# Ones beside the values for the softmax denominators, and first-layer inverse slots turned by DMA

**Trace summary.** One profiled execution on the slowest core, in us unless ns is written; L12 is line 12 of the kernel. 1 busy time (PEld: TensorE's weight loads), 2 busy tenths in 40 slices (PEclk: granted clock), 3 DMA queues, 4 the chain that ended last, 5 costly groups with the idle time before them and its releaser, 6 DMA issues.

```text
span 1268.3 us, 36893 instructions
## 1 busy us (share of the span) xinstructions
PE 1107.3 (87%) x14528; PEld 793.9 (63%) x14528; DVE 906.1 (71%) x1818; ACT 797.2 (63%) x1467; POOL 595.0 (47%) x1213
## 2 busy tenths in 40 slices
PE   5768899999999999999989989986878877998991
PEld 1113576676677677677677677775545444798990
DVE  4865789998899999899977877884457566251232
ACT  3756888888998898897876766753334333332330
POOL 2434467667567667667655755654010005004404
PEclk9878999999999999999999999997699888998996
DMA  7012222222222212222223222412001104398982
GB/s 248 1 43 69 54 72 54 55 68 60 52 66 54 58 48 77 53 56 71 54 48 90 54 63 63 71 33 31 8 14 22 30 7 140 113 301 272 337 291 54
DMA packets 131662, 106.33 MB, mean 84 GB/s; under 512 B 60113, under 2 KB 119377, under 8 KB 131233
## 3 DMA queue, kind: packets, MB, share of 16 engines
q1 hardware_dynamic: 129440, 99.76, 27.9%
q0 software_dynamic: 2048, 4.20, 1.0%
HBM read 84.06 MB, written 15.73 MB: 79 GB/s over the span
## 4 chain that ended last, share of the span: by engine, by line
PE 51%; DVE 22%; issue 11%; POOL 6%; ACT 5%; DMA 2%; SPq 2%; DVEq 0%; POOLq 0%; ACTq 0%
PE bank L1052 6%; PE pair L732 5%; DVE vc L1499 4%; PE bank L1006 3%; PE bank L1059 3%; DVE AM L1569 3%; PE pair L696 3%; DVE kc L1499 3%; PE bank L834 2%; PE bank L784 2%; POOL xs L2007 2%; PE bank L879 2%; PE pair L850 2%; PE bank L773 2%; PE bank L826 2%
## 5 line engine op out<-in xcount | busy, mean ns | idle before, releaser
L1953 POOL TENSOR_TENSOR SU<-SU 128x14 f32<-128x14 f32 (+6 forms) x448 | 161.5, 360 | 34.9
L1957 POOL TENSOR_TENSOR SU<-SU 128x14 f32<-128x14 f32 (+6 forms) x448 | 147.5, 329 | 35.1
L1499 DVE SCALAR_TENSOR_TENSOR vc<-vy,conv,vc 128x512 f32<-128x512 f32 x192 | 152.2, 793 | 13.9 <-ACT vc L1194 13.5
L1499 DVE SCALAR_TENSOR_TENSOR kc<-ky,conv,kc 128x512 f32<-128x512 f32 x162 | 126.9, 808 | 10.7 <-ACT kc L1168 9.8
L2033 POOL TENSOR_TENSOR RR<-RR,nh 128x8 f32<-128x8 f32 x32 | 65.2, 2036 | 138.6 <-DVE RR L1641 138.5
L1839 DVE TENSOR_TENSOR vy<-bank,vc 128x512 f32<-128x512 f32 x46 | 31.8, 692 | 98.7 <-PE bank L1052 97.5
L732 PE MATMUL pair<-SM,KQ 64*128 64x128 f32 (+1 forms) x512 | 74.8, 369 | 18.1 <-DVE AM L1569 14.1
L1929 POOL TENSOR_TENSOR st<-st,nh 128x4 f32<-128x4 f32 x16 | 19.0, 1186 | 120.0 <-DVE st L1475 111.2
L696 PE MATMUL pair<-xnT,WQ 128*128 128x512 f32 x128 | 74.3, 663 | 0.2 <-DVE SM L1518 0.2
L664 PE MATMUL pair<-xnT,WQ 128*128 128x512 f32 x128 | 72.7, 653 | 1.5 <-ACT xnT L1156 0.8
L1802 DVE TENSOR_REDUCE SM<-pair 128x4 f32<-128x1024 f32 x32 | 39.1, 1222 | 41.5 <-PE pair L964 40.5
(11 more groups left out here) (315 smaller groups left out, 3190.6 us busy)
## 6 DMA issues: line engine op xcount, KB each, us to landing
AM<-in_wex_dram SPq DMA_DIRECT2D x32, 768.0 KB, 5.5
SM<-dscr SPq DMA_DIRECT2D x58, 256.0 KB, 3.7
V<-in_wex_dram SPq DMA_DIRECT2D x14, 768.0 KB, 5.0
et<-dscr SPq DMA_DIRECT2D x38, 256.0 KB, 3.7
SM<-fscr SPq DMA_DIRECT2D x64, 128.0 KB, 3.0
scratch<-AM SPq DMA_DIRECT2D x128, 48.0 KB, 1.8
SU<-scratch SPq DMA_DIRECT2D x256, 15.5 KB
xs<-idle SPq DMA_DIRECT2D x2, 1472.0 KB, 9.2
```

What stands on the lines that cost most here:

```text
L1499: e.scalar_tensor_tensor(c, y[:, :, k:k + 256], conv[:, ct, k:k + 1], c, ALU.mult, ALU.add).then_inc(s_c, 1)
L1953: e.tensor_tensor(tmp[:, 0:k, 0:15 - k], sub[:, 0:k, k:k + 1].to_broadcast([128, k, 15 - k]), sub[:, k:k + 1, k + 1:16].to_broadcast([128, ...
L1957: e.tensor_tensor(sub[:, 0:k, k + 1:16], sub[:, 0:k, k + 1:16], tmp[:, 0:k, 0:15 - k], ALU.subtract).then_inc(s_su, 1)
```

**Timings so far.**

| what | value |
|---|---|
| time, median of 3 (lowest to highest) | 1298.65 us (1297.44 to 1306.99) |
| span of the profiled execution | 1268.3 us |
| busy share of the span: PE, DVE, ACT, POOL | 87%, 71%, 63%, 47% |
| of 400 to 500 us: PE, DVE, ACT, POOL busy | 96.87, 94.25, 85.05, 66.36 us |
| granted clock of TensorE, 400 to 500 us | 1.00 |
| GpSimd's substitutions, first start to last start | 115.1 to 856.2 us |
| attention, values and sums (L1006), first and last start | 943.6 to 1103.3 us |

**Reference program.**

```python
# block 1: per head, over time t
S = a_t * (S - b_t * k_t (k_t . S)) + k_t v_t
o_t = q_t . S                      # then RMS norm, and Wo
# block 2
x = x + layernorm(x) @ sign(W).T
# block 3
att = einsum('bsgmd,btgd->bgmst', q, k) / scale
att = softmax(where(causal, -inf, att), axis=-1)
ctx = einsum('bgmst,btgd->bsgmd', att, v)
# block 4: 8 experts, the top 2 for each token
x = x + moe(layernorm(x))
```

**Patch.** Attention: the values' stationary tiles carry ones in columns that held zeros, 16 columns from the values, so that the matmuls of `pv` leave sums in the other half of each 32 rows; the matmuls of `sum` go. ScalarE copies one half of the bank twice with masks, VectorE combines both halves, swaps the sums by a shuffle, inverts and multiplies. First layer: the products of both heads are one instruction (the PSUM banks are paired otherwise for that), the slots go from SU through DRAM into Y0 by DMA (`turned`), `inv_turn` and `inv_y0` go, `inv_w0` becomes two masked copies of ScalarE, `inv_p1` takes half the width, and GpSimd scales the next keys and clears half of Y0 within the substitution.

```diff
-        bank = [D2[i // 2][:, 512 * (i % 2):512 * (i % 2) + 512] for i in range(4)]
+        bank = [D2[i % 2][:, 512 * (i // 2):512 * (i // 2) + 512] for i in range(4)]
...
             def blocks(n, new):
...
                 if n:
-                    e.wait_ge(s_i0, 3 * n - 2)
+                    e.wait_ge(l_y0, 128 * n)
...
+            def turned(n):
+                e.wait_ge(s_su, NSU * n + NSU)
+                if n:
+                    e.wait_ge(l_y0, 128 * n)
+                for a in range(4):
+                    e.dma_start(yscr[a], sub[32 * a:32 * a + 16, :, :]).then_inc(l_yw, 16)
+                e.wait_ge(l_yw, 64 * n + 64)
+                for a in range(4):
+                    for h in range(2):
+                        e.dma_start(Y0[32 * a + 16 * h:32 * a + 16 * h + 16, :, 16 * h:16 * h + 16],
+                                    yscr[a, 8 * h:8 * h + 8].rearrange("j r t -> r j t")).then_inc(l_y0, 16)
...
                 if n + 1 < NN: exponents(n + 1)
+                if n: turned(n - 1)
                 blocks(n, new and n + 1 < NN)
...
-            def values(kind, ch, q, c):
+            def values(ch, q, c):
...
                     for m in range(4):
+                        o = 256 * (m // 2) + 128 * c
                         for g in range(4):
...
-                                           ONESM[:, m, :] if kind == "sum" else VZ[q % 2][:, 2 * ch + t, m, g, :],
+                            ins = e.matmul(bank[5][32 * g:32 * g + 32, o:o + 128], VZ[q % 2][:, 2 * ch + t, m, g, :],
...
+            def inv_w0(n):                                          # ScalarE
+                e.wait_ge(s_iy, 2 * n + 1)
+                if n:
+                    e.wait_ge(s_yfd, n)
+                e.activation(YP[:, :, 0:32], Y0[:, :, :], ACT.Copy, scale=minus_even32)
+                e.activation(YP[:, :, 32:64], Y0[:, :, :], ACT.Copy, scale=minus_odd32).then_inc(s_w0, 1)
...
+                elif kind == "ctx":                                 # ScalarE
...
+                    e.activation(SV, bank[5][:, 256:512], ACT.Copy, scale=even16).then_inc(s_cs, 1)
+                    e.activation(VM, bank[5][:, 256:512], ACT.Copy, scale=odd16).then_inc(s_cs, 1)
...
-            def am(n, i):                                           # VectorE
+            def am(n, part):
...
+                G = D2[1][:, :].rearrange("p (h c) -> p h c", h=GH)
+                E = ER[q % 5]
...
-            def inv_turn(n):
...
-            def inv_y0(n):
...
             def inv_x0(n):
-                e.wait_ge(s_i0, 3 * n + 2)
+                e.wait_ge(l_y0, 128 * n + 128)
                 e.transpose(X0[:, :, :], Y0[:, :, :]).then_inc(s_ix, 1)
...
             def inv_p1(n):
                 e.wait_ge(s_ia, 2 * n + 2)
-                e.tensor_tensor(PP[:, :, :], wide(bank[4]), lmask[:, :].unsqueeze(1).to_broadcast([128, NJ, 64]), ALU.mult).then_inc(s_ip, 1)
+                e.tensor_scalar(PP[:, :, 0:32], wide(bank[4])[:, :, 0:32], odd32, None, ALU.mult).then_inc(s_ip, 1)
...
                 elif kind == "ctx":                                 # VectorE
...
-                    e.reciprocal(RC[ch], bank[5][:, 256:512]).then_inc(s_dc, 1)
...
+                    e.scalar_tensor_tensor(RC[ch], bank[5][:, 0:256], odd16, SV, ALU.mult, ALU.add).then_inc(s_dc, 1)
...
+                    e.scalar_tensor_tensor(CT[ch], bank[5][:, 0:256], even16, VM, ALU.mult, ALU.add).then_inc(s_dc, 1)
...
+                    e.stream_shuffle(RC[ch], RC[ch], SWAP).then_inc(s_dc, 1)
...
+                    e.reciprocal(RC[ch], RC[ch]).then_inc(s_dc, 1)
...
+                    e.tensor_tensor(CT[ch], CT[ch], RC[ch], ALU.mult).then_inc(s_dc, 1)
...
-            def substitute(n, late):                                # GpSimd
+            def substitute(n, key):
...
                 for k in range(14, 0, -1):
-                    if late and k == 11:
+                    if k == 11 and n + 1 < NN:
                         scaled(n + 1)
+                    if k == 9 and key is not None:
+                        norm(key)
+                    if k == 7:
+                        if n:
+                            e.wait_ge(s_w0, n)
+                        c += 1
+                        e.memset(Y0[:, :, 16:32], 0.0).then_inc(s_su, 1)
...
+            def ones_beside(i):
+                for m in range(4):
+                    o = (8 * m + 16) % 32
+                    ins = e.memset(VZ[i][:, :, m, :, o:o + 8], 1.0)
+                ins.then_inc(s_one, 1)
...
-                if g + 1 < NN and not late: scaled(g + 1)
```

More of the change, by code:

```diff
@@ L82, in program @@
         PP0 = sb("PP0", [128, NJ, 32])
-        bmask = sb("bmask", [128, 97])
-        mask16, mask32, odd16 = bmask[:, 0:32], bmask[:, 32:96], bmask[:, 96:97]
+        bmask = sb("bmask", [128, 5])
+        odd16, even16, odd32, minus_even32, minus_odd32 = (bmask[:, k:k + 1] for k in range(5))
         idle = sb("idle", [128, 512], BF16)
@@ L142, in program @@
         CT = [Uf[:, 512 * i + 256:512 * i + 512] for i in range(2)]
+        VM, SV = SU[:, 0:256], SU[:, 256:512]
+        SWAP = [(k + 16) % 32 for k in range(32)]
+        NDC = 5
         XE = [a.rearrange("p (t n) -> p t n", t=8) for a in (etf, qbf)]
@@ L163, in program @@
         IW = [PPf[:, 312 + NS * i:312 + NS * i + NS].bitcast(U32) for i in range(2)]
-        (l_x, l_id, l_wq, l_cv, l_wab, l_gate, l_mask, l_wo) = (
-            sem(f"l_{n}") for n in ("x", "id", "wq", "cv", "wab", "gate", "mask", "wo"))
+        (l_x, l_id, l_wq, l_cv, l_wab, l_mask, l_wo) = (
+            sem(f"l_{n}") for n in ("x", "id", "wq", "cv", "wab", "mask", "wo"))
         l_aw, l_zero, l_rep = sem("l_aw"), sem("l_zero"), [sem(f"l_rep{q}") for q in range(NP)]
         s_out = sem("s_out")
-        s_set, s_zero, s_gexp = sem("s_set"), sem("s_zero"), sem("s_gexp")
+        s_set, s_zero, s_once = sem("s_set"), sem("s_zero"), sem("s_once")
         s_nst, s_nvar, s_nrs, s_nxn, s_ntr, s_nxT = (
@@ L187, in program @@
         s_fb, s_fd = [sem("s_fb0"), sem("s_fb1")], [sem(f"s_fd{i}") for i in range(3)]
-        s_bi, s_su, s_i0, s_iy, s_ix, s_ia, s_ip, s_ib, s_ic, s_in, s_id, s_yfd, s_yfo, s_yfc = (
-            sem(f"s_{n}") for n in ("bi", "su", "i0", "iy", "ix", "ia", "ip", "ib", "ic", "in", "id", "yfd", "yfo", "yfc"))
+        s_bi, s_su, s_iy, s_ix, s_ia, s_ip, s_ib, s_ic, s_in, s_id, s_yfd, s_yfo, s_yfc = (
+            sem(f"s_{n}") for n in ("bi", "su", "iy", "ix", "ia", "ip", "ib", "ic", "in", "id", "yfd", "yfo", "yfc"))
+        l_yw, l_y0, s_w0 = sem("l_yw"), sem("l_y0"), sem("s_w0")
         s_bo = [sem(f"s_bo{a}") for a in range(4)]
@@ L195, in program @@
             sem(f"s_{n}") for n in ("o", "ot", "ms", "mt", "r1", "r2", "wo", "x"))
-        s_sgn, s_sgp, s_sgx = sem("s_sgn"), sem("s_sgp"), sem("s_sgx")
+        s_sgp, s_sgx = sem("s_sgp"), sem("s_sgx")
         s_one = sem("s_one")
@@ L201, in program @@
         s_un, s_em = [sem("s_un0"), sem("s_un1")], [sem("s_em0"), sem("s_em1")]
-        s_tp, s_cm, s_ct, s_cq, l_mx, s_sm, s_dc, s_eo, s_xa = (
-            sem(n) for n in ("s_tp", "s_cm", "s_ct", "s_cq", "l_mx", "s_sm", "s_dc", "s_eo", "s_xa"))
+        s_tp, s_cm, s_ct, s_cq, l_mx, s_sm, s_cs, s_dc, s_eo, s_xa = (
+            sem(n) for n in ("s_tp", "s_cm", "s_ct", "s_cq", "l_mx", "s_sm", "s_cs", "s_dc", "s_eo", "s_xa"))
         RD, RD4 = 34, 17
@@ L418, in program @@
         NS_SET = 8
-        NSU = 29
+        NSU = 30
         NK0 = 2 * LAG + 2
@@ L439, in _ @@
             e.dma_start(sgn[:, :], sgn_d).then_inc(l_wo, 16)
-            e.wait_ge(s_zero, 4)
+            e.wait_ge(s_zero, 6)
             def factors(p):
@@ L464, in exponents @@
                     if q >= 5:
-                        e.wait_ge(s_am, 2 * (q - 4))
+                        e.wait_ge(s_am, q - 4)
                     elif q >= 3:
@@ L489, in blocks @@
             def blocks(n, new):
-                e.wait_ge(s_am, 6 * n + 6)
+                e.wait_ge(s_am, 3 * n + 3)
                 if n:
@@ L527, in replicate @@
                     elif q == 1:
-                        e.wait_ge(s_am, 6 * NN)
+                        e.wait_ge(s_am, 3 * NN)
                         e.wait_ge(s_gk, 3 * NN)
@@ L596, in _ @@
                     for k in range(8 * (n - NN + 3), 8 * (n - NN + 4)): replicate(0, k)
+            turned(NN - 1)
             for t in range(NTICK):
@@ L659, in kproj @@
                     else:
-                        e.wait_ge(s_am, 6 * g + 5)
+                        e.wait_ge(s_am, 3 * g + 3)
                 elif t >= 2:
@@ L724, in gram @@
                 if n or i:
-                    e.wait_ge(s_am, 6 * n + 2 * i)
+                    e.wait_ge(s_am, 3 * n + i)
                 for b, s0, o, w in spans(i):
@@ L844, in out @@
                 else:
-                    e.wait_ge(s_am, 6 * (n + 2) + 6)
+                    e.wait_ge(s_am, 3 * (n + 2) + 3)
                     if n:
@@ L873, in wout @@
                 elif n < NN - 3:
```

(98 more changed lines are left out.)

61 lines of the change are left out of this document (20 added, 41 removed).

**After the run.** Change in run time: +15.7%.

| | before | after |
|---|---|---|
| time, median of 4 runs beside each other | 1300.6 us | 1503.39 us |
| lowest to highest | 1297.44 to 1306.99 us | 1497.23 to 1505.9 us |
| ratio, with its 95% interval | | 1.1565 (1.1516 to 1.1614) |
| span of the traced execution | 1268.3 us | 1502.1 us |
| one substitution's start to the next, mean of 31 | 23.91 us | 30.43 us |

The kernel takes 1.1565 of the time. Nearly all of it is in the first layer: 31 intervals between substitutions, each longer by 6.52 us, are 202 us, and the times differ by 202.8 us.

The account below looks back on a forecast made before the run. The bound was taken to be a serial loop of GpSimd's substitution and the DMA SyncE issues for it. 1298.65 + 223 (first layer) - 8 (attention) = 1514 us, range 1440 to 1565.

Parts of the forecast that it names:

- The main cause: First layer: the slots' DMA in SyncE's queue makes the substitution loop serial; slower by over 1% was given 0.90.
- the ring: First layer, substitution and SyncE's queue in series: 31.1 us a step, 7.2 us more in each of 31 intervals, 223 us.
- the stores' landing: First layer, SyncE's queue: the wait until the slots' four stores have landed in DRAM, put at 1.5 us.
- The eight loads of the slots: First layer, SyncE's queue: bringing the slots back from DRAM, put at 5.2 us.
- their four stores: First layer, SyncE's queue: sending the slots out to DRAM, put at 1.9 us.
- less contention: First layer, GpSimd: may take back 0.8 us of the 31.9 us step.
- The scaled keys inside the substitution: First layer, GpSimd: scaling that used to run while GpSimd waited now lengthens the substitution by 1.3 us.
- VectorE's relief: First layer's steady stretch: less work on VectorE alone could give back no more than TensorE's 3%.
- The attention term: Attention: sums worth 22.6 us leave, mostly on the chain, against eight longer combinations; net about -8 us.
- longer combinations: Attention, around the reciprocal: two copies, one more combining pass and a shuffle, perhaps 1.5 us for each of eight.

**Why the prediction was right, and where it was off.**

**The main cause was named.** The kernel is slower because the slots, the inverted 16x16 diagonal blocks, now go from GpSimd's tile through DRAM by twelve DMA, in SyncE's one queue, after one substitution has ended and ahead of the stores and loads that the next one needs. Substitution, stores, a wait for them, loads, the next stores and the next loads follow one another as a ring, and none overlaps. The interval between substitutions rose from 23.91 to 30.43 us; 31 of them make 202 us, and the times, 1503.39 and 1300.6, differ by 202.8 us. With the slots turned by VectorE again and nearly all else of the change kept (one masked product takes its full width again), the kernel took 1325.9 us instead of 1503.4: 177.5 us go with the detour. With one pause of 1.5 us taken out of the detour and every byte kept, the interval fell by 1.36 us and the time by 42.1 us, 31 times as much. With the detour's twelve DMA issued in each step but with no engine's work waiting for them, the time rose by only 18.7 us. So it is their place in the order, not the traffic.

**The size of the ring.** It was forecast as 31.1 us, of a substitution of 14.5 us (0.8 less for contention) and 17.4 us from its end to the next start. Measured: 30.43 us, of 13.3 us and 17.0 us, the means of 32 substitutions and of the 31 gaps between them. The queue's old pieces carried over: the loads for the substitution took 5.2 us to issue before and 5.19 in the new kernel. For the stores' landing 1.5 us were put down with no row behind them; it held the queue for 1.51 us. The eight loads of the slots took 3.64 us, not 5.2, and their four stores 2.55 to 2.97, not 1.9, in the two steps looked at. These are the two pieces of the gap that were off, one each way, so part of the gap's good fit is luck. The 14.5 us started from one step's 12.9 us, while the mean before was 12.1. The substitution grew by 1.2 us, against about 1.6 us of work moved into it by the forecast; that less contention gave the difference is not shown.

On the landing the Trainium skill, "DMA: Bandwidth & Descriptors", section "Anatomy of one DMA — SWDGE (gpsimd) path", says that a DMA issued by GpSimd has a fixed cost of about 2 us, most of it the receipt of the write. The detour's DMA are issued by SyncE instead, and the trace has a time of the same order for them: the loads of 8 KB land a median of 1.7 us after their issue; no run here splits that time. The same page of the Trainium skill, section "Issuing engines are not separate DMA queues", calls the time on the issuing sequencer usually small beside the DMA itself. For one load the trace agrees, with a median of 0.43 us of the queue against those 1.7 us. But eight of them in one queue occupy it for 3.64 us, about twice one landing, and that is on the path.

**The scaled keys inside the substitution.** GpSimd's scaling of the next unit's keys was put at 1.3 us on the ring. With VectorE turning the slots, taking the keys out of the substitution again gave 0.48 us a step and 15.9 us in all: the substitution shortened by 1.3 us, but the gap behind it grew by 0.8 us. In the full change the whole substitution, keys and clearing together, is 1.2 us longer than before, 37 us in 31 steps; the keys' part of that was not measured by itself.

**VectorE's relief.** The reasoning was that it could return at most TensorE's 3%. (VectorE's own share in the stretch from 400 to 500 us is 94%, not the 93% that was said of it.) With the slots turned by VectorE and the scaled keys outside the substitution, and with the joint products of both heads, ScalarE's copies, and the norm and clearing inside the substitution still there, the kernel took 1309.95 us (1.0097 of before, 1.0063 to 1.0131), against 1300.25 us (1.0034) with the attention part alone. So the joint products and ScalarE's doubled copy bring no net gain here. All these together cost about 8 us by the two ratios, and which of them does was not taken apart.

**The attention term is the step that failed.** The prediction gave the attention part -8 us: the matmuls that summed the exponents for the denominators, 22.6 us, go, "most of it on the chain", against "perhaps 1.5 us on the chain for each of eight" longer combinations that replace them. With the attention part alone the kernel took 1.0034 of before (1.0004 to 1.0063), about 4 us more. With those matmuls left out and nothing in their place the kernel before gained 14.6 us (ratio 0.9887, 0.9824 to 0.9951), not the 20 us that the forecast implies. So the longer combination cost 19 us by the two ratios, not 12. Each of these two sizes is uncertain by some 8 or 9 us, so neither is shown to be off by itself; that their sum was off is.

Two things in the traces bear on it. The next scores on TensorE wait for a maximum that comes behind the combination in VectorE's program, 21.8 us in all with the attention part and 9.7 us before; the growth, 12 us, is about what was forecast for the combination. And TensorE's granted clock, which the forecast left out, is lower in the stretch of the values: 0.90 before, 0.83 without the sums, 0.77 with the attention part. Its mean over the launch, in all timed runs, was 0.931 before and 0.918 with the attention part alone. With as many matmuls, TensorE was busy 11.1 us longer in the last of these stretches than in the one without the sums. How much of the 19 us is the wait's, how much the clock's, and how much the combination's earlier tick was not separated.

The sum came out 11 us high, 1514 for 1503.4. The ring was 21 us too long (223 for 202), the gain of 8 us in attention was not there, and the kernel before took 2 us more beside this run than the sum started from. The errors point opposite ways, so the total is closer than its largest piece.

**What to carry to other kernels.**

Before work leaves an engine for a DMA queue, write down the queue's own order: what it waits for, what stands behind it, and whether the result is needed by the next thing in the same queue. A detour of store, landing and loads lengthens each turn when it is part of the ring that feeds the next turn, however idle the engine becomes that it relieves. Here the detour held the queue for 7.8 us and the gap grew by 5.3 us, as the old gap still had some slack in it; once the ring binds, each microsecond on it counts in full or nearly so (1.36 of 1.5 us). And matmuls taken out of a stretch in which TensorE also waits can be worth less than their rows add up to (14.6 us of 22.6 here, with an interval of 6 to 23). What replaces them must be weighed against the real gain, and against what stands behind it in the program of its engine.

**What the runs showed that was not expected.**

- TensorE's granted clock was lower where matmuls had been removed: in the values' stretch 0.90 before (134.0 us busy of 159.7), 0.83 without the sums (114.6 of 152.4), 0.77 with the longer combination (125.8 of 168.1). The last two have the same matmuls, and TensorE was busy 11.1 us longer with them in the last, where it also waited longer for VectorE's maxima (21.8 us against 10.2). These are single traces. Over whole launches the mean clock was 0.918 with the attention part alone (10 runs) against 0.931 beside it before (13 runs), and without the sums 0.928 (4 runs) against 0.932 (10 runs), a difference within their spread.
- Eight loads of 8 KB that gather 64-byte rows took less of the queue, 3.64 us, than the eight of 15.5 KB with long rows, 5.19 us; four stores of 64-byte rows took more, 2.55 to 2.97 us in the steps shown, than the four of the products, 1.92 us.
